# The outputs of a local-attention tile in two row halves, with V's projection between them

## The chip, the cores and the metric

The kernel runs on one core of a Trainium2 chip. The metric is the device time of one execution in microseconds (us), the median of the runs. Five engines run programs of their own and wait for each other on semaphores: TensorE (PE; its weight loads are shown apart as PEld), VectorE (DVE), ScalarE (ACT), GpSimd (POOL) and SyncE (SP), which issues the DMA transfers.

## What is computed

Two blocks with adaptive layer norm over x of 8 x 512 x 128, in float32. Block 0 is causal attention without projections and a mixture of 32 experts. Block 1 is attention with a relative bias and, as its second half, six layers of local attention with an MLP. Nearly two thirds of the time go to these six layers, and the change touches only them:

```python
# each of DEPTH = 6 layers, HEADS = 16, DIM_HEAD = 64, WINDOW = 32
q, k, v = split(shift_tokens(x) @ Wqkv, 3)
q = l2norm(q) * qs;  k = l2norm(k) * ksc
q = q * cos * scale + rotate_half(q) * sin * scale      # k likewise, with 1 / scale
sim = einsum('bhwie,bhwje->bhwij', q, k2) * 8           # a window of 32 queries sees
attn = softmax(where(mask, -max, sim))                  # its own and the previous window
x = einsum('bhwij,bhwje->bhwie', attn, v2) @ Wo + x
x = (a * gelu(gate)) @ W2 + b2 + x                      # [a, gate] = layernorm(shift_tokens(x)) @ W1 + b1
```

## The kernel before

`local_layers` runs the six layers over the 8 batch elements one after the other, 48 iterations `it`. A batch element has TT = 4 tiles of 128 tokens. The order of the work is written out by hand: each engine has a function `slot(it, t, ...)` that is called for t = 2, 3, 4, 5, four slots to an iteration. The slot of t does the scores, softmax and outputs of tile t, prepares the queries and keys of tile t + 1 and projects tile t + 2, so tiles 4 and 5 belong to the next batch element. Each engine's code for two layers is unrolled into one loop body. The slot of t = 4 also holds the layer norm of the MLP, that of t = 5 the MLP itself (`widen`, `narrow`).

TensorE's slot (L1207 to L1233) is, in this order: `scores` (mask at L1133, scores at L1138), `project_out` of the tile before (L1178), `queries` (L1088), `turn_probabilities` (transposes, L1148), `keys` (L1097), `outputs` (L1164), `vals` (V's projection, L1107), `turn_queries` (L1115), `turn_keys` (L1124), `turn_outputs` (L1171). At t = 4 `turn_normal` (L1185) follows, at t = 5 `transpose_x` (L1078) and `narrow` (L1203); at t = 5 `widen` (L1196, L1197) stands behind `vals`.

Heads go in 8 pairs: rows 0 to 63 of a tile of probabilities hold one head of the pair, rows 64 to 127 the other. Scores and outputs are small matmuls on 64 rows x 32 columns of the array, one for each pair p, row half r and window w: 64 matmuls of 64 columns. In float32 each is two MATMUL and two LDWEIGHTS records, so a tile has 128 of each. The outputs of row half r go to PSUM bank O_AT + r.

`outputs` waits for ACT's copy of the turned probabilities (`ptc`, L1301), for the residual of the tile before (`res`) and for the transfers into VB (`s_vb`). `vals` overwrites the two banks C_AT in which the queries were; it waits for ACT's squares of the queries (`sq`, L1274) and for DVE's three products with the rotary tables (`rq`, L1380 and twice L1386). 8 records of TensorE make V.

The others in a slot: DVE takes `maxima` (L1404, L1408), the residual (L1431), `sums` (L1413), the products of the queries (L1380, L1386), at t = 4 the moments (L1437, L1441), the products of the keys, `normalise` of the outputs (L1421, waits for `o`), at t = 4 `normal` (L1447), and the square sums (L1392). ACT takes roots (L1313), exp (L1297), squares (L1274), the probabilities' copy (L1301), squares again, and the copies of V (L1280), of the queries (L1285), of the keys (L1291) and of the outputs (L1306). The next slot's scores wait for the copies of the queries and keys. POOL adds and scales the rotated queries and keys (L1540, L1546). SyncE moves V into VB behind `vc` (L998, L999).

Of the kernel before, what the change touches and what calls it, by code (L numbers as in the profile page):

```python
# [24 lines left out]
TT = SEQ // 128  # L25
# [805 lines left out]
def local_layers(sb, sem, s_alone, dr, ident, identb, psum, x_out, nlayers, nbatch):  # L831

    PS = psum
    S_AT, O_AT, C_AT, D_AT = 0, 2, 4, 6

    def bank(i):
        return PS[:, i, :]
# [37 lines left out]
    VA = sb("VA", [128, 2 * TT + 1, 512])  # L875
    VB = sb("VB", [128, 2 * TT, 512])
# [6 lines left out]
    PT = sb("PT", [128, PAIRS, 128])  # L883
# [18 lines left out]
    s_vb = [sem(f"vb_filled{i}") for i in range(2)]  # L902
    NVB = 4 * 16
# [21 lines left out]
    def alone(eng):  # L925

        eng.sem_inc(s_alone, 1)
# [5 lines left out]
    def tile(eng, name, it, t, n=None):  # L934

        k = c[name]
        n = k.per if n is None else n
        eng.wait_ge(k.sem, it * (TT * k.per) + (t * k.per + k.credit + n))

    def wait(eng, name, it, n=None):  # L940

        k = c[name]
        eng.wait_ge(k.sem, it * k.per + (k.credit + (k.per if n is None else n)))

    def done(name):
        return c[name].sem
# [123 lines left out]
    def tensor_program(pe):  # L1070
# [4 lines left out]
        def transpose_x(it):  # L1075
            pe.wait_ge(s_xa, (it + 1) * 16)
            for j in range(TT):
                last = pe.transpose(XAT[:, 128 * j:128 * j + 128], XA[:, j, :], ident)  # L1078
            last.then_inc(done("xt"), 1)

        def queries(it, t, par):
            j = t % TT
            tile(pe, "vc", it, t - 1)
            if j == 0:
                wait(pe, "hid", it + (t // TT - 2))
                wait(pe, "xs", it + t // TT)
            for k in range(2):
                last = pe.matmul(bank(C_AT + k), XS[:, 128 * j:128 * j + 128], WQKV[par][:, 512 * k:512 * k + 512],  # L1088
                                 start=True, stop=True)
            last.then_inc(done("q"), 1)  # L1090

        def keys(it, t, par):
            j = t % TT
            tile(pe, "pr", it, t - 2)
            tile(pe, "kc", it, t - 2)
            for k in range(2):
                last = pe.matmul(bank(S_AT + k), XS[:, 128 * j:128 * j + 128], WQKV[par][:, INNER + 512 * k:INNER + 512 * k + 512],  # L1097
                                 start=True, stop=True)
            last.then_inc(done("k"), 1)

        def vals(it, t, par):
            j = t % TT
            tile(pe, "sq", it, t, 1)
            tile(pe, "rq", it, t)
            for m in range(2):
                for r in range(2):
                    last = pe.matmul(bank(C_AT + m)[64 * r:64 * r + 64, :], XS[:, 128 * j + 64 * m:128 * j + 64 * m + 64],  # L1107
                                     WQKV[par][:, 2 * INNER + 512 * r:2 * INNER + 512 * r + 512], start=True, stop=True)
            last.then_inc(done("v"), 1)

        def turn_queries(it, t):
            tile(pe, "nr", it, t, 1)
            tile(pe, "ptc", it, t - 1)
            for p in range(PAIRS):
                last = pe.transpose(bank(D_AT + p // 4)[:, 128 * (p % 4):128 * (p % 4) + 128],  # L1115
                                    ROT[t % 2][:, 0, 128 * p:128 * p + 128], ident)
            last.then_inc(done("qt"), 1)

        def turn_keys(it, t):
            tile(pe, "nr", it, t)  # L1120
            tile(pe, "sq", it, t + 1)
            tile(pe, "rk", it, t + 1)
            for p in range(PAIRS):
                last = pe.transpose(bank(S_AT + p // 4)[:, 128 * (p % 4):128 * (p % 4) + 128],  # L1124
                                    ROT[t % 2][:, 1, 128 * p:128 * p + 128], ident)
            last.then_inc(done("kt"), 1)

        def scores(it, t):
            j = t % TT
            tile(pe, "qc", it, t)  # L1130
            tile(pe, "kc", it, t)
            for r in range(2):
                pe.matmul(bank(S_AT + r), identb, MASKB[:, min(j, 1), :], start=True, stop=True)  # L1133
            for p in range(PAIRS):
                for r in range(2):
                    rows = slice(64 * r, 64 * r + 64)
                    for w in range(4):
                        last = pe.matmul(bank(S_AT + r)[32 * w:32 * w + 32, 64 * p:64 * p + 64], QT[rows, p, 32 * w:32 * w + 32],  # L1138
                                         KT[rows, p, 128 * j + 32 * w:128 * j + 32 * w + 64], start=False, stop=True,
                                         skip_group_check=True)  # L1140
            last.then_inc(done("sc"), 1)

        def turn_probabilities(it, t):
            tile(pe, "ex", it, t)
            if t % TT == 2:
                wait(pe, "xo", it - 1)
            for p in range(PAIRS):
                last = pe.transpose(bank(D_AT + p // 4)[:, 128 * (p % 4):128 * (p % 4) + 128],  # L1148
                                    PR[:, p, :, :].rearrange("p r c -> p (r c)"), ident)
            last.then_inc(done("pt"), 1)  # L1150

        def outputs(it, t):
            j = t % TT
            tile(pe, "ptc", it, t)
            tile(pe, "res", it, t - 1)
            pe.wait_ge(s_vb[t % 2], it * (TT // 2 * NVB) + (t // 2 + 2) * NVB)
            alone(pe)
            for p in range(PAIRS):
                for r in range(2):
                    rows = slice(64 * r, 64 * r + 64)  # L1160
                    for w in range(4):
                        g = 4 * j + w
                        v = VA[rows, g // 2 + 1, 64 * p:64 * p + 64] if g % 2 else VB[rows, g // 2, 64 * p:64 * p + 64]
                        last = pe.matmul(bank(O_AT + r)[32 * w:32 * w + 32, 64 * p:64 * p + 64], PT[rows, p, 32 * w:32 * w + 32], v,  # L1164
                                         start=True, stop=True)
            last.then_inc(done("o"), 1)

        def turn_outputs(it, t):
            tile(pe, "on", it, t)
            for p in range(PAIRS):  # L1170
                last = pe.transpose(bank(O_AT + p // 4)[:, 128 * (p % 4):128 * (p % 4) + 128],  # L1171
                                    ON[:, p, :, :].rearrange("p r c -> p (r c)"), ident)
            last.then_inc(done("ot"), 1)

        def project_out(it, t, par):
            tile(pe, "oc", it, t)
            for p in range(PAIRS):
                last = pe.matmul(bank(O_AT)[:, 0:D], OT[:, p, :], WO[par][:, p, :], start=(p == 0), stop=(p == PAIRS - 1))  # L1178
            last.then_inc(done("wo"), 1)
# [8 lines left out]
        def widen(it, par, i):  # L1188
            at, m = BLK[i]
            if i == 0:  # L1190
                tile(pe, "ptc", it, 5)
            elif i == 1:
                tile(pe, "vc", it, 7)
            else:
                wait(pe, "hid", it, 2)
            pe.matmul(GATE[i][0:m, :], W1[par][:, DI + at:DI + at + m], XN1[:], start=True, stop=True).then_inc(done("w1"), 1)  # L1196
            pe.matmul(LIN[i][0:m, :], W1[par][:, at:at + m], XN1[:], start=True, stop=True).then_inc(done("w1"), 1)  # L1197
# [9 lines left out]
        def slot(it, t, par, ahead, feed=True):  # L1207
            scores(it, t)
            if t != 4 or feed:
                project_out(it, t - 1, ahead if t == 5 else par)  # L1210
            queries(it, t + 2, ahead)
            if feed and t == 5:
                wait(pe, "xn1", it)
            turn_probabilities(it, t)
            keys(it, t + 2, ahead)
            outputs(it, t)
            vals(it, t + 2, ahead)
            if feed and t == 5:
                widen(it, par, 0)
                widen(it, par, 1)  # L1220
                wait(pe, "hid", it, 1)
            turn_queries(it, t + 1)
            if feed and t == 5:
                widen(it, par, 2)
            turn_keys(it, t + 1)
            turn_outputs(it, t)
            if feed and t == 4:
                turn_normal(it)
            if t == 5:
                tile(pe, "qc", it, 6)  # L1230
                transpose_x(it + 2)
                if feed:
                    narrow(it, par)  # L1233
# [589 lines left out]
```

## Time and profile before

| | |
|---|---|
| median of 3 runs | 5858.76 us (5856.02 to 5861.70) |
| the profiled execution's own time | 5861.58 us |
| its span | 5859.8 us |
| busy, share of the span | PE 87%, PEld 52%, DVE 70%, ACT 56%, POOL 33% |
| mean granted clock of TensorE | 0.945 of 2.4 GHz |
| DMA | 213.60 MB, mean 36 GB/s |
| instruction queue q8 | 614 packets, 10.06 MB |

The rows below are from the one profiled execution. L1164 is line 1164 of the kernel. A wait whose releaser is "issue" is time in which the engine waited for nothing that the profile shows. The ends of matmul records are modelled; their starts are measured. A granted clock of 1.00 is 2.4 GHz, 0.50 is 1.2 GHz.

### The profile page before, as it was taken

What the parts mean: (1) busy time and instruction counts of PE and PEld (TensorE: products, weight loads), DVE (VectorE), ACT (ScalarE), POOL (GpSimd) and SP (SyncE); (2) the same over time, 40 slices, a digit from 0 to 9 for tenths busy, and PEclk for the clock granted to TensorE, in tenths of its full rate; (3) what the DMA queues carried; (4) which work ended last, traced back from release to release, by engine and by line L of the source; (5) the groups of instructions that cost most, each with busy time, mean ns of one, the idle gap of its engine ahead of it and who ended that gap; (6) DMA issues with size and microseconds to landing.
All of it is one profiled execution on the core that took longest, in us unless ns stands there. A gap on an engine that the chain in (4) does not pass through costs nothing. (4 is left out here: it accounts for less than half of the span.)

```text
span 5859.8 us, 181102 instructions
## 1 busy us (share of the span) xinstructions
PE 5081.7 (87%) x73288; PEld 3075.2 (52%) x73288; DVE 4077.2 (70%) x8121; ACT 3263.3 (56%) x4469; POOL 1906.9 (33%) x1113
## 2 busy tenths in 40 slices
PE   6888888888888688899989889999989898999996
PEld 2444443444444365656656556656555565565654
DVE  4556566565655577777777677777777777777776
ACT  3444464454544466666666566666665665666664
POOL 0000000000000144444444444444444444444443
PEclk8889898898998899999999999999999999999998
DMA  2000000000000121112111211121111211121113
GB/s 94 3 7 5 3 5 3 7 5 3 7 1 7 41 62 42 45 42 65 45 39 45 61 42 43 45 61 46 42 42 42 62 42 41 45 63 42 43 42 81
DMA packets 222878, 213.60 MB, mean 36 GB/s; under 512 B 78027, under 2 KB 190942, under 8 KB 220494
## 3 DMA queue, kind: packets, MB, share of 16 engines
q1 hardware_dynamic: 222030, 201.62, 13.6%
q8 instruction: 614, 10.06, 0.7%
q14 instruction: 234, 1.92, 0.1%
HBM read 67.20 MB, written 18.94 MB: 15 GB/s over the span
## 5 line engine op out<-in xcount | busy, mean ns | idle before, releaser
L1540 POOL TENSOR_TENSOR l_ROT<-l_ROT,l_T 128x1024 f32<-128x1024 f32 x392 | 926.9, 2369 | 761.5 <-DVE l_T L1386 751.6
L1546 POOL TENSOR_TENSOR l_ROT<-l_ROT,l_RN 128x1024 f32<-128x1024 f32 x390 | 733.6, 1902 | 889.4 <-ACT l_RN L1313 889.4
L503 ACT ACTIVATE b_PR<-b_SPO,b_NB 128x128 f32<-128x128 f32 (+3 forms) x1024 | 554.8, 560 | 291.4 <-DVE b_NB L625 269.0
L625 DVE CUSTOM_DVE_ANT_0 b_SPO<-banks,b_BIAS 128x128 f32<-128x128 f32 (+3 forms) x1024 | 488.6, 486 | 225.9 <-PE banks L354 139.1
L1280 ACT ACTIVATE l_VA<-banks 128x1024 f32<-128x1024 f32 x196 | 201.0, 1025 | 660.3 <-PE banks L1107 660.3
L1264 ACT ACT_TABLE_LOAD x437 | 560.7, 1283 | 11.0 <-issue 3.3
L1380 DVE TENSOR_TENSOR l_ROT<-banks,l_ROPE 128x1024 f32<-128x1024 f32 x392 | 479.1, 1222 | 98.7 <-ACT l_SQ L1274 88.9
L1274 ACT ACTIVATE l_SQ<-banks 128x1024 f32<-128x1024 f32 x392 | 401.2, 1024 | 181.1 <-PE banks L1097 101.5
L1386 DVE TENSOR_TENSOR l_T<-banks,l_ROPE 128x512 f32<-128x512 f32 x784 | 500.8, 680 | 0.0
L365 PE MATMUL banks<-w_ident,b_PR 128*128 128x128 f32 x2560 | 447.0, 291 | 37.2 <-ACT b_PR L503 37.2
L365 PEld LDWEIGHTS banks<-w_ident,b_PR 128*128 128x128 f32 x2560 | 274.1, 141 | 363.5 <-DVE b_PT L225 113.7
L1392 DVE TENSOR_REDUCE l_SS<-l_SQ 128x16 f32<-128x1024 f32 x392 | 457.4, 1207 | 0.0
L1404 DVE TENSOR_REDUCE l_MX<-banks 128x16 f32<-128x1024 f32 x194 | 237.3, 1223 | 313.2 <-PE banks L1138 313.2
L1107 PE MATMUL banks<-l_WQKV,l_XS 128*64 128x512 f32 x1568 | 431.9, 670 | 15.3 <-issue 9.8
L1178 PE MATMUL banks<-l_WO,l_OT 128*128 128x128 f32 x3088 | 428.9, 295 | 17.8 <-issue 17.8
L808 POOL TENSOR_SCALAR b_QM<-b_QF,b_HM 128x512 f32<-128x512 f32 x64 | 44.2, 693 | 1189.9 <-ACT b_QF L495 861.5
L1178 PEld LDWEIGHTS banks<-l_WO,l_OT 128*128 128x128 f32 x3088 | 387.8, 203 | 37.9 <-issue 20.5
L1297 ACT ACTIVATE l_PR<-l_PR 128x1024 f32<-128x1024 f32 x194 | 205.0, 1057 | 338.4 <-DVE l_PR L1408 338.4
L1088 PE MATMUL banks<-l_WQKV,l_XS 128*128 128x512 f32 x784 | 384.2, 613 | 3.0 <-DVE l_XS L1372 1.8
L1164 PEld LDWEIGHTS banks<-l_VB,l_PT 64*32 64x32 f32 x12416 | 257.9, 105 | 239.0 <-issue 238.7
L1138 PE MATMUL banks<-l_KT,l_QT 64*32 64x64 f32 x24832 | 299.1, 226 | 82.7 <-issue 82.6
L1097 PE MATMUL banks<-l_WQKV,l_XS 128*128 128x512 f32 x784 | 369.1, 593 | 0.0
(195 smaller groups left out, 9774.8 us busy)
## 6 DMA issues: line engine op xcount, KB each, us to landing
l_VB<-l_VA SPq DMA_DIRECT2D x784, 128.0 KB, 2.3
l_XA<-scratch_x_work SPq DMA_DIRECT2D x51, 256.0 KB, 2.8
l_XR<-scratch_x_work SPq DMA_DIRECT2D x49, 256.0 KB, 3.4
scratch_x_work<-l_XO SPq DMA_DIRECT2D x48, 256.0 KB, 3.2
l_WQKV<-in_Wqkv SPq DMA_DIRECT2D x7, 1536.0 KB
l_XL<-l_XRES SPq DMA_DIRECT2D x193, 32.0 KB
l_XL<-l_XRES SPq DMA_DIRECT2D x193, 31.8 KB
b_PT<-scratch_ebrow SPq DMA_DIRECT2D x4, 1024.0 KB, 9.5
```

The lines of the kernel that those rows point to most:

```text
L365: last = pe.transpose(TP[u % 3][:, 128 * kt:128 * kt + 128], PR[u % NS][:, 128 * kt:128 * kt + 128], ident)
L503: act.activation(PR[u % NS][:, 0:n], SP_[u % NS][:, 0:n], ACT.Exp, bias=NBI[u % NS][:], scale=-1.0)\
L625: ve.tensor_tensor_reduce(out=SP_[u % NS][:, 0:n], in0=SC[u % NS][:, 0:n], in1=bias, scale=-1.0, scalar=3e38, op0=ALU.add, op1=ALU.min, ac ...
L1107: last = pe.matmul(bank(C_AT + m)[64 * r:64 * r + 64, :], XS[:, 128 * j + 64 * m:128 * j + 64 * m + 64], WQKV[par][:, 2 * INNER + 512 * r: ...
L1178: last = pe.matmul(bank(O_AT)[:, 0:D], OT[:, p, :], WO[par][:, p, :], start=(p == 0), stop=(p == PAIRS - 1))
L1264: act.activation(WARM[:, n:n + 1], ONE[:], (ACT.Sqrt, ACT.Exp, ACT.Gelu)[n])
L1274: act.activation(SQ[:, i, :], two(C_AT if i == 0 else S_AT).rearrange("p r c -> p (r c)"), ACT.Square)\
L1380: ve.tensor_tensor(ROT[t % 2][:, i, :].rearrange("p (h d) -> p h d", d=LD), src, ROPE[par][:, j, 2 * i].unsqueeze(1).broadcast_to([128, LH ...
L1386: ve.tensor_tensor(dst[:, :, a, :], src[:, :, 1 - a, :], ROPE[par][:, j, 2 * i + 1, 32 * a:32 * a + 32].unsqueeze(1).broadcast_to([128, LH ...
L1392: ve.tensor_reduce(SS[:, LH * i:LH * i + LH], SQ[:, i, :].rearrange("p (h d) -> p h d", d=LD), AX.X, ALU.add)\
L1540: pool.tensor_tensor(x, x, T2[:, i, :], ALU.add).then_inc(done("ad"), 1)
L1546: pool.tensor_tensor(x, x, RN[:, LH * i:LH * i + LH].unsqueeze(2).broadcast_to([128, LH, LD]), ALU.mult).then_inc(done("nr"), 1)
```

## The change

`outputs` gets a third argument, `half`. The waits stand at the head of half 0 alone, each half issues the 32 matmuls of its row half (pairs, then windows), and the semaphore `o` is raised at the end of half 1. In TensorE's `slot`, half 0 stands where the outputs stood, then comes `vals`, then half 1. Nothing else is changed: the scores and the softmax stay whole, and the number of matmuls is the same.

```diff
-        def outputs(it, t):
+        def outputs(it, t, half):
             j = t % TT
-            tile(pe, "ptc", it, t)
-            tile(pe, "res", it, t - 1)
-            pe.wait_ge(s_vb[t % 2], it * (TT // 2 * NVB) + (t // 2 + 2) * NVB)
-            alone(pe)
+            if half == 0:
+                tile(pe, "ptc", it, t)
+                tile(pe, "res", it, t - 1)
+                pe.wait_ge(s_vb[t % 2], it * (TT // 2 * NVB) + (t // 2 + 2) * NVB)
+                alone(pe)
+            rows = slice(64 * half, 64 * half + 64)
             for p in range(PAIRS):
-                for r in range(2):
-                    rows = slice(64 * r, 64 * r + 64)
-                    for w in range(4):
-                        g = 4 * j + w
-                        v = VA[rows, g // 2 + 1, 64 * p:64 * p + 64] if g % 2 else VB[rows, g // 2, 64 * p:64 * p + 64]
-                        last = pe.matmul(bank(O_AT + r)[32 * w:32 * w + 32, 64 * p:64 * p + 64], PT[rows, p, 32 * w:32 * w + 32], v,
-                                         start=True, stop=True)
-            last.then_inc(done("o"), 1)
+                for w in range(4):
+                    g = 4 * j + w
+                    v = VA[rows, g // 2 + 1, 64 * p:64 * p + 64] if g % 2 else VB[rows, g // 2, 64 * p:64 * p + 64]
+                    last = pe.matmul(bank(O_AT + half)[32 * w:32 * w + 32, 64 * p:64 * p + 64], PT[rows, p, 32 * w:32 * w + 32], v,
+                                     start=True, stop=True)
+            if half:
+                last.then_inc(done("o"), 1)
...
             keys(it, t + 2, ahead)
-            outputs(it, t)
+            outputs(it, t, 0)
             vals(it, t + 2, ahead)
+            outputs(it, t, 1)
```

## Rows read from the trace of the kernel before

**Rows 1.** Busy time by stretch (columns: PE, PEld, DVE, ACT, POOL, clock, DMA), local layers
```profile
2080.00:5800.00 3720.00, 3361.47 (x63723) 2218.93 (x63721) 2814.36 (x3918) 2308.01 (x2771) 1753.38 (x932) 0.97 0.19 48
```

**Rows 2.** Waits of TensorE, local layers (us in total, times, longest)
```profile
PE banks L1164 <- issue: 116.9, 57, 2.8
PE banks L1138 <- issue: 82.6, 44, 2.6
...
PE banks L1178 <- issue: 17.8, 17, 1.9
PE banks L1107 <- issue: 9.8, 10, 2.2
```

**Rows 3.** Timeline of TensorE, one slot of t = 2 (start us, us, what)
```profile
3715.44 0.60 PE L1133 MATMUL banks<-l_MASKB,w_identb 128*128 128x512 bf16 x2
...
3722.14 1.88 PE L1097 MATMUL banks<-l_WQKV,l_XS 128*128 128x512 f32 x4
...
3725.36 1.94 PE L1107 MATMUL banks<-l_WQKV,l_XS 128*64 128x512 f32 x8
3727.23 1.09 PE L1115 MATMUL banks<-w_ident,l_ROT 128*128 128x128 f32 x8
...
3730.44 0.38 PE L1133 MATMUL banks<-l_MASKB,w_identb 128*128 128x512 bf16 x1 [0.37 <-ACT l_KT L1291]
```

**Rows 4.** Timelines of DVE and ACT, the same slot
```profile
3723.75 1.28 DVE L1386 TENSOR_TENSOR l_T<-banks,l_ROPE 128x512 f32<-128x512 f32 x2
...
3727.45 1.21 DVE L1421 TENSOR_TENSOR l_ON<-banks,l_RS 128x1024 f32<-128x1024 f32 x1
...
3728.36 1.03 ACT L1285 ACTIVATE l_QT<-banks 128x1024 f32<-128x1024 f32 x1
```

**Rows 5.** The outputs of this slot: busy time of L1164, and its last record
```profile
3723.90:3724.20 0.30, 0.25 (x32) 0.25 (x33) 1.00 0.05 9
...
3725.22 0.22 PE L1164 MATMUL banks<-l_VA,l_PT 64*32 64x64 f32 x1
```

**Rows 6.** Two bursts of L1164 that pause: busy time to the pause, and timeline
```profile
2374.90:2376.20 1.30, 1.12 (x91) 0.97 (x92) 1.00 0.07 14
...
2857.60:2859.20 1.60, 1.47 (x127) 1.30 (x127) 1.00 0.06 13
...
2375.00 0.24 PE L1164 MATMUL banks<-l_VB,l_PT 64*32 64x64 f32 x1
...
2378.27 0.21 PE L1164 MATMUL banks<-l_VA,l_PT 64*32 64x64 f32 x1 [2.15 <-issue]
```

**Rows 7.** DMA queues (packets, MB, share of 16 engines), local layers
```profile
q8 instruction: 512, 8.39, 1.0%
```

**Rows 8.** Timeline of TensorE: slots of t = 4 with and without a pause
```profile
2272.06 0.59 PE L1133 MATMUL banks<-l_MASKB,w_identb 128*128 128x512 bf16 x2 [0.37 <-ACT l_KT L1291]
...
2283.81 1.94 PE L1107 MATMUL banks<-l_WQKV,l_XS 128*64 128x512 f32 x8
...
2288.99 0.59 PE L1133 MATMUL banks<-l_MASKB,w_identb 128*128 128x512 bf16 x2
...
3749.13 0.59 PE L1133 MATMUL banks<-l_MASKB,w_identb 128*128 128x512 bf16 x2 [0.37 <-ACT l_KT L1291]
...
3766.04 0.59 PE L1133 MATMUL banks<-l_MASKB,w_identb 128*128 128x512 bf16 x2
```

**Rows 9.** Busy time just behind a pause, all engines (clock third from the end)
```profile
3856.00:3859.00 3.00, 3.00 (x9) 0.78 (x6) 0.58 (x1) 0.23 (x1) 3.00 (x4) 0.53 0.00 0
```

**Rows 10.** Timeline of TensorE: matmuls on 32 columns in block 0
```profile
1024.49 2.36 PE L379 MATMUL banks<-b_PT,b_VP 128*32 128x512 f32 x32 [0.76 <-ACT b_PT L508]
```

**Rows 11.** Timelines of DVE and TensorE, a slot of t = 5
```profile
2299.42 1.28 DVE L1386 TENSOR_TENSOR l_T<-banks,l_ROPE 128x512 f32<-128x512 f32 x2
...
2300.75 1.94 PE L1107 MATMUL banks<-l_WQKV,l_XS 128*64 128x512 f32 x8
2302.62 1.13 PE L1196 MATMUL banks<-l_XN,l_W 128*128 128x512 f32 x2
```

## The prediction

> **What bounds the kernel now.** I read first how busy the engines are in the local layers, which are 3720 of the 5860 us: TensorE works 3361 us at a mean granted clock of 0.97, VectorE 2814 us [rows 1]. The stage is 192 slots of four kinds (t = 2, 3, 4, 5; I call them A, B, C, D), 48 of each. The chain that ended last only names the closing sum and is of no use here, so the next view is what TensorE waits for [rows 2]. The reader should see that the largest entry names no engine: 116.9 us in 57 waits inside the outputs (L1164) are put down to "issue". The scores (L1138) have 82.6 us in 44.
>
> Then one undisturbed A slot in order of time [rows 3 to 5]. It runs from 3715.44 to 3730.44, 15.0 us. keys start at 3722.14, the outputs at 3723.95 (rows 5: busy for the last 0.25 us before 3724.20), vals at 3725.36, turn_queries at 3727.23. So vals comes 1.41 us after the outputs' start, turn_queries 3.28 us after it. What follows hangs on TensorE: turn_queries ends at 3728.32, ACT's copy of the queries starts at 3728.36, the keys' copy comes next, and the 0.37 us wait of the next slot is for that copy.
>
> **The pauses.** The 128 matmul records of the outputs and their 128 weight loads are, with the scores, the densest instructions. When they pause, they pause late: after 91 matmul records in the earliest case, after 127 in the latest [rows 6]; in the timeline the other 55 lie between. A pause lasts 2.05 us in the mean, 2.8 at most [rows 2]. In the stage TensorE issued 63723 matmuls and 63721 loads [rows 1] while 512 packets of 16 KB came on the instruction queue [rows 7], one for 249 of these instructions. A burst of 256 thus nearly always holds the end of a packet. I read a pause as TensorE's sequencer waiting for its next packet: where the packet ends in the last 30% of a burst, its successor is asked for only as the burst begins, and 256 instructions are gone in 1.3 us. The Trainium skill (Runtime: NRT & Kernel Launch, "Instruction fetch mechanics") tells of refills in blocks of 256 instructions, which rows 7 bear out, and says that the pace of issue hides them, which the 57 waits of rows 2 do not bear out. Were fetching hidden, the pauses would have another cause and might stay; rival 1 gives that time.
>
> **What the change gives.** It makes of one burst two of 64 matmul records, with the 8 records of vals (1.8 us) between. The paused burst that starts at 2375.00 resumes at 2378.27 [rows 6], so the packet is there 3.3 us after the outputs' start. A packet that ends late in today's burst would be needed in the second half, which by the working below starts 2.96 us after the outputs and lasts 0.9. One that ends in the first half is the case that never pauses today. So I take all pauses of L1164 as gone, but for a few tenths, and three more at the border to vals, in the 9.8 us of L1107 [rows 2]. Counted in the timeline, 15 are in A, 15 in B, 12 in C, 18 in D. Those in C are worth nothing: a C slot with a pause (vals only 11.75 us after its start) runs from 2272.06 to 2288.99, 16.93 us, one without from 3749.13 to 3766.04, 16.91 us [rows 8], because DVE's normal (L1447) sets the end there. 48 are left. Each costs its wait, 2.05 us. It also costs clock: behind a pause the granted clock stands at 0.53 in a stretch of 3 us [rows 9], 1.2 GHz for nearly all of it. A mean of 0.97 over 3720 us is 223 us at that level; half of it, 112 us, is lost, and over some 128 pauses (57 + 44 + 17 + 10 [rows 2]) that is 0.9 us each. Gain: 48 x 2.95 = 142 us. It is 0 if the pauses stay.
>
> **What it costs.** (a) *The halves.* Today the matmuls take 2 row halves x 4 column strips of the array in turn, eight parts. The first 32 records start within 0.25 us [rows 5], under 8 ns each and so some 60 ns for each part; the rest go at 10 to 11 ns, the pace of issue. With one row half only four parts take turns. Four strips do work side by side: in L379, 32 records on strips of 32 columns, two on each strip of 512, 384, 256 and 128 columns, take 2.36 us, hence 2560 columns per strip at 0.83 ns plus a tail [rows 10]. 64 columns are 53 ns, with a little between two records 56: a record needs 56 / 4 = 14 ns, and a half 64 x 14 = 0.90 us. Bounds: 0.64 us (today's mean of 10 ns stays) and 1.27 us (a half lasts as long as the first to the last start of today's burst, 3723.95 to 3725.22). I take 0.90, since the quick start already feeds each half of the array at this rate.
> (b) *A new wait.* vals waits for the products of the queries (L1386), which end at 3725.03, 1.08 us after the outputs' start [rows 4]. Today the burst hides that. The first half, 0.90 us and 0.10 for the change of shape (3725.22 to 3725.36 less the last record's 53 ns), ends at 1.00, so vals starts at about 1.15. Behind it in TensorE's queue stand the second half and all that follows. The price lies between 0 and 0.3 us and nothing is gained by it; I take 0.15, as the products' end leaves it.
> (c) *Two more changes of shape*, 0.1 us each, are in the spacings used here.
> A and B: vals at 1.15, the second half 1.81 later (keys to outputs, 3722.14 to 3723.95), turn_queries 1.00 later: 3.96 against 3.28. ACT's copy of the queries no longer follows on copy_values, -0.03: 0.65 us. For 96 slots 62 us.
> C: TensorE has the pause's 2 us to spare, so 0.65 costs nothing. Without that cover it would be 48 x 0.65 = 31 us.
> D: exp comes later here, the products end at 2300.70, vals starts at 2300.75 already and the MLP's first matmul at 2302.62 [rows 11]. vals stays, and the second half now lies behind it: 1.81 + 1.00 for 1.87, +0.94 us. 48 x 0.94 = 45 us.
> (d) *The later end of the outputs.* normalise (L1421) starts at 3727.45, 3.50 us after the outputs' start [rows 4]; the second half ends at 3.9, so DVE starts it 0.5 us later. turn_outputs, which needs it, comes 0.65 later itself, and so do the scores that DVE takes next: nothing. In C the moments stand before it. If DVE were short of time there, it would be up to 0.5 us a slot.
> (e) copy_values and SyncE's transfers to VB come some 0.25 us earlier in A to C; nobody reads them before the outputs of two slots on: nothing.
> The Trainium skill (TensorEngine Tiling (Array Packing), "Tiling Modes") says that a change of tiling mode drains the array. Rows 3 and 5 show 0.1 us for it; were it 0.24 us, a whole record, A, B and D would pay 0.28 more, 40 us.
> Cost: 62 + 45 = 107 us. With halves of 0.64 us it is 0.43 in A and B and 0.68 in D, 74 us; with 1.27 us it is 1.32 and 1.36, 192 us.
>
> **Sum.** -142 + 107 = -35 us. The profiled execution took 5861.6 us, 1.8 more than its span of 5859.8; the median of the runs, 5858.8, is 0.05% below. 5858.8 - 35 = 5824 us.
>
> **Rivals.** 1. *The pauses stay* (slower). The request for the next packet follows the number of instructions issued, and they move into the second half: 5858.8 + 107 = 5966 us; if half of them stay, 5895. Slower begins when fewer than 36 of the 48 go. For it: the 44 pauses of the scores show that a dense burst can pause wherever a packet ends late. Against: nearly 3 us now lie ahead of the second half. 2. *The halves last 1.27 us* (slower): 5858.8 - 142 + 192 = 5909 us. Against it: rows 5 and 10. 3. *The halves last 0.64 us* and a pause is worth 3.3 us: 5858.8 - 158 + 74 = 5775 us. 4. *Nothing to measure*: gain and cost meet, which needs an error of only 35 us in either.
>
> **How the numbers follow.** Forecast 5824 (5790 to 5848): 0.52. Rival 1 in full 0.10, in half 0.10. Rival 2: 0.08. Rival 3: 0.10. Rival 4: 0.10. Within 0.2%, 12 us, is about what a measurement of this kernel can't tell from no change. Faster 0.62, same 0.10, slower 0.28. The range for 8 in 10 leaves out rival 1 in full and the far ends of 2 and 3: 5778 to 5905.
>
> **What would show it.** Right: the "issue" waits of the outputs fall from 57 to a few and the scores' stay near 44; an undisturbed A slot lasts 15.65 us, a C slot 16.9; vals starts 1.15 us after the outputs, and turn_queries 1.0 us after the second half. Wrong: "issue" waits in the second half; a C slot beyond 17 us; halves of 0.64 or 1.27 us; a lower clock where nothing pauses.

## The result, and the profile after

The changed kernel takes 5764.26 us (median of 4 runs, 5760.37 to 5768.90) against 5857.68 us: a ratio of 0.9839, 95% interval 0.9823 to 0.9854, 93 us faster. The prediction was 5824 us (5778 to 5905). The direction was right; the gain is nearly three times the forecast one, and the time lies below the range. The profiled execution took 5762.9 us, its span is 5761.1.

Throughout, the "sum of the slots" is from the first mask record of TensorE in the layers (L1133) to the last: 191 slots, 3716 us before and 3619 after. "Undisturbed" is the median of the slots in which nothing pauses for over 1 us. Slots are numbered from 0 and include the two ahead of the loop; TensorE's loop body holds 64 slots and is run three times, so that slot 17 of a repeat is number 17, 81 or 145. In the traces of all kernels but before, the first of the two mask records of every slot is missing: a slot is counted there from the second to the second, and the wait of 0.37 us ahead of it reads 0.59.

What TensorE waits for in the local layers of the changed kernel (us in total, times, longest), and the busy time of the same stretch. They answer to [rows 2] and [rows 1]:

```profile
PE banks L1133 <- ACT l_KT L1293: 56.6, 96, 0.6
PE banks L1138 <- issue: 52.8, 34, 2.1
...
PE banks L1179 <- issue: 13.4, 15, 1.4
...
2080.00:5700.00 3620.00, 3365.28 (x63512) 2281.02 (x63685) 2821.48 (x3915) 2301.84 (x2769) 1755.55 (x932) 0.99 0.20 49
```

The 57 "issue" waits of the outputs and the 10 of vals are gone: neither line has an entry any more. The scores' are not where the prediction left them: 34 for 44, 52.8 us for 82.6. And the granted clock is 0.99 for 0.97. Within the slots the trace has 62 stretches at 1.2 GHz before, 225 us, and 11 after, 41 us. Each of the 62 begins within 1.6 us of the end of a pause of over 1 us; of 113 such pauses 51 have no such stretch behind them.

An undisturbed A slot (t = 2) of TensorE, from its second mask record, which is missing here, at 3753.43 to 3769.17. It answers to [rows 3 to 5]:

```profile
3759.90 1.88 PE L1097 MATMUL banks<-l_WQKV,l_XS 128*128 128x512 f32 x4
3761.72 0.24 PE L1164 MATMUL banks<-l_VB,l_PT 64*32 64x64 f32 x1
...
3762.60 0.22 PE L1164 MATMUL banks<-l_VA,l_PT 64*32 64x64 f32 x1
3762.85 1.94 PE L1107 MATMUL banks<-l_WQKV,l_XS 128*64 128x512 f32 x8
3764.71 0.24 PE L1164 MATMUL banks<-l_VB,l_PT 64*32 64x64 f32 x1
...
3765.59 0.22 PE L1164 MATMUL banks<-l_VA,l_PT 64*32 64x64 f32 x1
3765.74 1.09 PE L1115 MATMUL banks<-w_ident,l_ROT 128*128 128x128 f32 x8
...
3769.17 0.38 PE L1133 MATMUL banks<-l_MASKB,w_identb 128*128 128x512 bf16 x1 [0.59 <-ACT l_KT L1293]
```

The 64 records of a half start within 0.88 us, vals 1.13 after the outputs, turn_queries 1.03 after the second half: 15.74 us for 15.00. A D slot (t = 5), for [rows 11]:

```profile
3739.12 1.94 PE L1107 MATMUL banks<-l_WQKV,l_XS 128*64 128x512 f32 x8 [0.35 <-DVE l_T L1388]
...
3742.01 1.12 PE L1197 MATMUL banks<-l_XN,l_W 128*128 128x512 f32 x2
```

vals to `widen` is 2.89 us for 1.87: the second half now lies there. By slots, in us, all 191 (undisturbed medians; in brackets how many slots have a pause of over 1 us in the outputs, and in the scores; the 18 of D before are 15 in the outputs and 3 at the border to vals):

| slot | before | after | sum before | sum after |
|---|---|---|---|---|
| A, t = 2 | 15.00 (15, 2) | 15.74 (0, 0) | 780.3 | 763.6 |
| B, t = 3 | 14.91 (15, 12) | 15.65 (0, 5) | 817.1 | 774.2 |
| C, t = 4 | 16.92 (12, 13) | 16.94 (0, 15) | 867.4 | 851.8 |
| D, t = 5 | 24.61 (18, 14) | 25.86 (0, 8) | 1251.2 | 1229.0 |

The undisturbed D slots of the kernel before lie between 23.6 and 25.0 us, so that this median is known to 0.2 us at best; e5 gives 24.83.

### The profile page after: what moved, and what is told of

Same layout as the page of the kernel before. It is cut to its first block and busy times, and to the rows that moved or that the text cites. A ratio compares the mean times of both kernels' runs of the same rounds, so it can differ in the third digit from the quotient of the medians.

```text
span 5761.1 us, 180908 instructions
## 1 busy us (share of the span) xinstructions
PE 5085.2 (88%) x73094; PEld 3139.4 (54%) x73288; DVE 4085.1 (71%) x8121; ACT 3259.5 (57%) x4469; POOL 1909.0 (33%) x1113
## 5 line engine op out<-in xcount | busy, mean ns | idle before, releaser
L1164 PEld LDWEIGHTS banks<-l_VB,l_PT 64*32 64x32 f32 x12416 | 363.5, 107 | 332.8 <-issue 332.6
L1164 PE MATMUL banks<-l_VB,l_PT 64*32 64x64 f32 x12416 | 426.6, 217 | 25.8 <-ACT l_PT L1303 25.6
L1164 PE MATMUL banks<-l_VA,l_PT 64*32 64x64 f32 x12416 | 426.0, 218 | 0.0
L1179 PE MATMUL banks<-l_WO,l_OT 128*128 128x128 f32 x3088 | 410.7, 287 | 13.7 <-issue 13.4
L1107 PE MATMUL banks<-l_WQKV,l_XS 128*64 128x512 f32 x1568 | 381.1, 607 | 26.7 <-DVE l_T L1388 21.8
L1179 PEld LDWEIGHTS banks<-l_WO,l_OT 128*128 128x128 f32 x3088 | 371.1, 196 | 33.7 <-issue 16.2
L1088 PE MATMUL banks<-l_WQKV,l_XS 128*128 128x512 f32 x784 | 375.7, 602 | 3.0 <-DVE l_XS L1374 1.8
```

Of the source, the lines that this page charges most:

```text
L1164: last = pe.matmul(bank(O_AT + half)[32 * w:32 * w + 32, 64 * p:64 * p + 64], PT[rows, p, 32 * w:32 * w + 32], v, start=True, stop=True)
```

## The experiments

Each ran beside the kernel before on the same chip; medians in us. "Outputs" and "scores" are TensorE's issue waits in these lines from 2080 to 5700 us (times / us; in the kernel before to 5800 us, where its layers end). The layers of e1, e4, e6 and e10 end 100 us or more later than that; in all of their layers the outputs have 57, 48, 112 and 48 waits. A and D are undisturbed slots, "1.2 GHz" the time at that level within the slots.

| kernel | median | ratio to before, 95% | outputs | scores | A | D | 1.2 GHz |
|---|---|---|---|---|---|---|---|
| before | 5857.7 | | 57 / 117 | 44 / 83 | 15.00 | 24.6 | 225 |
| the change | 5764.3 | 0.9823 to 0.9854 | 0 | 34 / 53 | 15.74 | 25.9 | 41 |
| e1 halves together | 5916.0 | 1.0076 to 1.0127 | 54 / 95 | 43 / 80 | 15.40 | 24.4 | 263 |
| e2 pairs 4, 4 | 5736.7 | 0.9775 to 0.9838 | 0 | 41 / 65 | 15.50 | 25.6 | 48 |
| e3 pairs 5, 3 | 5745.7 | 0.9780 to 0.9831 | 4 / 1 | 45 / 78 | 15.37 | 25.5 | 85 |
| e4 before, shifted | 5866.9 | 1.0009 to 1.0033 | 46 / 102 | 34 / 65 | 15.00 | 24.6 | 198 |
| e5 aligned | 5587.0 | 0.9538 to 0.9570 | 0 | 8 / 5 | 14.99 | 24.8 | 10 |
| e6 aligned late | 5990.1 | 1.0221 to 1.0255 | 106 / 214 | 47 / 76 | none | 24.9 | 311 |
| e7 the change, shifted | 5807.7 | 0.9904 to 0.9939 | 3 / 5 | 36 / 62 | 15.74 | 25.9 | 72 |
| e8 pairs 6, 2 | 5779.8 | 0.9870 to 0.9903 | 26 / 24 | 51 / 91 | 15.13 | 25.2 | 126 |
| e9 the change, aligned | 5723.2 | 0.9781 to 0.9825 | 0 | 25 / 41 | 15.74 | 25.9 | 44 |
| e10 aligned, scores late | 5910.7 | 1.0111 to 1.0152 | 46 / 93 | 48 / 96 | 14.99 | none | 201 |
| e11 the same, the change | 5819.7 | 0.9958 to 0.9984 | 0 | 38 / 61 | 15.74 | 25.9 | 27 |

The median of the kernel before was 5853.1 beside e1 to e4, 5847.2 beside e5 to e8, and 5838.7 beside e9 to e11.

### e1: the row halves without vals between

```diff
             outputs(it, t, 0)
+            outputs(it, t, 1)
             vals(it, t + 2, ahead)
-            outputs(it, t, 1)
```

> The two row halves stand back to back and vals follows them: the new order of the matmuls without the work between. Theory (the pauses go because the packet that is awaited has time to land while vals runs): here nothing lies between, the 256 instructions go in 2 x 0.88 = 1.8 us, the packet is there 3.3 us after the outputs' start as before, so the pauses stay, some 50 of them in the outputs, of about 1.6 us instead of 2.05 (the burst itself is 0.5 us longer). Undisturbed A and B slots last 0.4 to 0.5 us longer than before, the scores' pauses stay near 44, and the time is 5858 + 96 x 0.45 - 48 x 0.4 = some 5880 us (5860 to 5900). Rival (the order by row halves or its slower pace of issue does away with the pauses by itself): no pauses in the outputs, 5858 - 180 + 43 = some 5720 us.

```profile
PE banks L1166 <- issue: 94.6, 54, 2.5
PE banks L1138 <- issue: 79.8, 43, 2.4
```

The outputs' line is L1166 here. The pauses stay, in every slot in which they were before (19 in each repeat of 64) and in no other. So neither the order by row halves nor its slower pace removes them; vals between the halves does. The time was 36 us above the forecast: the pauses became shorter, 1.75 us for 2.05, but not the slots that have one. The A slots with a pause are 18.65 us long in the median against 18.57 before, and the slots without one +0.40.

### e2 and e3: a split by pairs of heads

```diff
+        PARTS = {0: [(p, r) for p in range(4) for r in range(2)], 1: [(p, r) for p in range(4, PAIRS) for r in range(2)]}
...
+            for p, r in PARTS[part]:
+                rows = slice(64 * r, 64 * r + 64)
```

Part 0, vals, part 1, with the waits ahead of part 0 and the semaphore behind part 1. e3 has 5 in the place of 4.

> Two parts of 64 records again with vals between, but split by the pairs of heads (0 to 3, then 4 to 7), so that both row halves of the array take turns in each part. Theory (the cost of the change is mostly the pace of a single row half, 14 ns a record against 8 to 10): a part lasts 0.55 to 0.65 us instead of 0.88, the second part starts still about 3 us after the first, an undisturbed A slot lasts 15.4 us against 15.74 and D 25.5 against 25.86, and no pause stands in the outputs. The time is 5764 - 144 x 0.33 = some 5716 us (5700 to 5735). Rival (a part's length comes from the new entry into it, not from the row half): parts of 0.88 us and 5764 us as with row halves.

> The split by pairs, at 5 and 3: first part 160 instructions, second 96. Theory (a packet that ends within the first 182 instructions after a wait never pauses TensorE, and the 1.8 us of vals cover the rest): no pause in the outputs, and since the products of the queries end 1.08 us after the outputs' start, a first part of 0.7 to 0.8 us costs vals nothing, while the second is shorter by 0.15 us than in the split at 4: A 15.25 us, and some 5700 us (5685 to 5725). Rival (the share of the burst that lies ahead counts, not the number of instructions): some pauses come back, 5 to 15 of them in the first part or at its border, 5730 us or more.

A part of 64 records starts within 0.64 us with both row halves in turn, and within 0.88 with one: 10 against 14 ns for a record. The undisturbed A slot is 0.24 us shorter than with row halves, which is just that; vals starts at 1.13 us in all versions (in e3 too, where the first part lasts 0.82), since it waits for the products. No pause is left in the outputs of either. Both miss their forecast, by 21 and 46 us, with what the forecast took as given: the scores' pauses, 34 in the changed kernel, are 41 and 45 here, for 44 before the change. At this alignment, then, their number falls with the row halves and not with the split by pairs; e7 and e11 ask the same at others.

### e4: the kernel before, 128 instructions later

```diff
+        for _ in range(128):
+            alone(pe)
         layers(pe, next_weights, body)
```

> The kernel before with 128 empty instructions of TensorE (increments of an idle semaphore) ahead of the six layers. They do no work; all packets of 256 instructions end 128 instructions earlier in the work that follows. Theory (a pause stands where a packet ends late in a burst of 256 instructions): the pauses of the outputs leave the slots in which they were and stand in others, in each repeat of 64 slots in those numbered 16, 19, 25, 28, 31, 34, 40, 43, 45, 46, 48, 57, 58, 60, 63, and those of the scores in 19, 21, 22, 24, 27, 33, 36, 39, 42, 51, 53, 54, 56; their number stays near 50 and 44 and the time within 10 us of 5858. Rival (a pause belongs to its slot: its data, its semaphores or a transfer of that moment): the same slots pause as before, in each repeat 17, 18, 27, 29, 30, 32, 41, 42, 44, 47, 50, 56, 59, 61, 62.

Slots 82 and 98, both A; first the kernel before, then e4:

```profile
3637.78 0.60 PE L1133 MATMUL banks<-l_MASKB,w_identb 128*128 128x512 bf16 x2
...
3649.55 0.21 PE L1164 MATMUL banks<-l_VA,l_PT 64*32 64x64 f32 x1 [2.05 <-issue]
...
3656.63 0.38 PE L1133 MATMUL banks<-l_MASKB,w_identb 128*128 128x512 bf16 x1 [0.37 <-ACT l_KT L1291]
...
3944.29 0.60 PE L1133 MATMUL banks<-l_MASKB,w_identb 128*128 128x512 bf16 x2
...
3959.29 0.38 PE L1133 MATMUL banks<-l_MASKB,w_identb 128*128 128x512 bf16 x1 [0.38 <-ACT l_KT L1291]
```

```profile
3654.81 0.38 PE L1133 MATMUL banks<-l_MASKB,w_identb 128*128 128x512 bf16 x1
...
3669.80 0.38 PE L1133 MATMUL banks<-l_MASKB,w_identb 128*128 128x512 bf16 x1 [0.59 <-ACT l_KT L1293]
...
3963.70 0.38 PE L1133 MATMUL banks<-l_MASKB,w_identb 128*128 128x512 bf16 x1
...
3976.59 0.31 PE L1164 MATMUL banks<-l_VB,l_PT 64*32 64x64 f32 x1 [3.44 <-issue]
...
3984.91 0.38 PE L1133 MATMUL banks<-l_MASKB,w_identb 128*128 128x512 bf16 x1 [0.59 <-ACT l_KT L1293]
```

The pause leaves the one slot for the other. Not one of the 64 slots pauses in its outputs in both kernels. Of the 15 slots named, 13 paused, each in every repeat of the loop. My list came from the trace; with the instructions counted in the program, every pause of the kernel before stands where it should: all slots whose packet ends 182 or more instructions behind the outputs' wait pause, 19 in each 64, and no other. In e4 that count adds slots 2, 13 and 14, which paused. Two (19 and 48, at 188) did not: TensorE had just paused in their project_out. Three paused beside the count: 11 and 40, where the packet ends with the burst, and 33, a D slot, at 172. Of the 13 slots named for the scores seven paused in every repeat, and four others did; here too, but for the first slot of the loop, none is a slot in which the scores paused before. So a pause belongs to the place of the packet's end, not to the slot. The time is 14 us above that of the kernel before beside it, and the added steps themselves took some 19 us, once.

### e5 and e6: aligned by filler

```diff
+        def fill(n):
+            for k in range(n // 4):
+                w = k % 4
+                rows = slice(64 * (k // 4 % 2), 64 * (k // 4 % 2) + 64)
+                pe.matmul(bank(D_AT + k // 4 % 2)[32 * w:32 * w + 32, 0:64], ident[rows, 0:32], ident[rows, 0:64], start=True, stop=True)
+            if n % 4:
+                pe.matmul(bank(D_AT)[:, 0:128], identb, identb, start=True, stop=True)
...
+            if t == 3:
+                alone(pe)
+                fill(52)
+            if t == 4 and not feed:
+                fill(222)
             turn_probabilities(it, t)
```

and `alone(pe)`, `fill(40)` in `turn_normal`, behind its first wait. e6 has `fill(146)` in the place of `fill(222)`. By the count above an iteration has 2722 instructions, and the 94 added ones make it 2816, which is 11 x 256.

> The kernel before, outputs whole and in their old place, with filler: 52 instructions (13 small matmuls into a bank that is free) and one semaphore step in each slot of t = 3, 40 and one in each of t = 4, and 222 once ahead of the layers. They do no useful work. By their count every iteration is a multiple of 256 instructions, and no packet ends in the last 30% of a burst of outputs or of scores (but for the scores of t = 2, in which such an end never paused). Theory (the end of a packet late in a burst is the whole cause, and costs what the trace puts beside it): hardly a pause in the outputs and the scores; the clock near 1.00; A 15.0, B 15.2 to 15.4, C 16.9, D 24.6 us, so a sum of slots near 48 x 71.9 + 25 = 3475 against 3716 us: 5853 - 241 = some 5610 us (5585 to 5650). Rival (packets only shift the pauses to another place, or more instructions cost as much as the pauses): the pauses are found elsewhere and the time is 5800 us or more.

> The same filler in the loop, but 146 instead of 222 instructions once ahead of it: all packets end 76 instructions later in each burst. Now in every iteration a packet ends late in the outputs of t = 2 and t = 3 and in the scores of t = 5. Theory: 48 pauses in each of these three places and none elsewhere. By the trace of before an A or B slot with a pause is 3.4 us longer, a D slot with one in the scores 1.0 us: 5610 + 96 x 3.4 + 48 x 1.0 = some 5985 us (5930 to 6040), by 146 instructions that differ in nothing but their number. Rival (the pauses in A and B are worth their wait alone, 2.05 us): some 5610 + 197 + 48 = 5855 us.

All issue waits of TensorE in e5 in the local layers, and its busy time from 2080 to 5400 us (clock third from the end):

```profile
PE banks L1133 <- issue: 5.7, 2, 2.9
PE banks L1138 <- issue: 5.4, 8, 1.9
...
2080.00:5400.00 3320.00, 3136.22 (x63109) 2101.02 (x63276) 2702.33 (x3768) 2225.65 (x2666) 1688.95 (x894) 1.00 0.21 51
```

e5 takes 5587 us, 260 us or 4.5% less than before, with more instructions and the outputs whole. The sum of its slots is 3446 against 3716 us, and but for four slots at the ends of the loop each kind is at its undisturbed length in the mean: A 15.05, B 15.24, C 16.94, D 24.85 us. The 270 us are the price of all pauses in these layers, less 16 us that B's filler costs (0.33 x 48) and 11 in D (24.83 for 24.61). The scores of A have their packet's end at 187 to 193 here in every iteration, and but for the loop's first slot they have no pause of over 1 us. It is the fastest kernel of this study. It was 23 us below the forecast.

e6, issue waits, and A slot 82 with its pause (it starts at 3716.03):

```profile
PE banks L1164 <- issue: 214.2, 106, 3.7
PE banks L1138 <- issue: 76.3, 47, 2.5
...
3727.28 0.21 PE L1164 MATMUL banks<-l_VB,l_PT 64*32 64x64 f32 x1 [1.79 <-issue]
...
3727.66 3.11 PE L1107 MATMUL banks<-l_WQKV,l_XS 128*64 128x512 f32 x8
3730.70 1.55 PE L1115 MATMUL banks<-w_ident,l_ROT 128*128 128x128 f32 x8
...
3734.59 0.38 PE L1133 MATMUL banks<-l_MASKB,w_identb 128*128 128x512 bf16 x1 [0.59 <-ACT l_KT L1306]
...
3728.50:3732.00 3.50, 3.50 (x14) 1.54 (x11) 3.34 (x5) 1.02 (x1) 1.83 (x1) 0.54 0.02 5
```

76 instructions fewer, once, ahead of the layers make it 403 us slower than e5. The outputs of A pause in 48 of 48 slots, those of B in 43, the scores of D in 46; unforeseen, so do the outputs of D in 21, with their packet's end at 172; at 169, in the later iterations, they do not. (The row of waits ends at 5700 us and so counts fewer.) This slot shows what a pause is worth in A when the clock falls behind it. It is 18.57 us long for 14.99: 3.57 us, of which the wait is 1.79. The rest is clock: behind the pause it stands at 0.54, 1.2 GHz, and vals takes 3.11 us for 1.94, turn_queries 1.55 for 1.09. That is 1.2 and 0.5 us. The clock falls behind 31 of the 48 pauses of A; the slots with that pause alone are 18.34 us long in the mean, 3.35 us above the undisturbed ones.

By the means or medians of such slots one pause in the outputs costs 2.4 us in B (102 us over 43; the packet ends at 253 to 248 of 256), and 4.3 us in D (29.93 us with both pauses, 25.59 with the scores' alone), and one in the scores of D 0.8.

The Trainium skill (Runtime: NRT & Kernel Launch, "Instruction fetch mechanics") has the pace of issue hide the fetching of instructions. e5 against e6 does not bear that out for bursts like these.

### e7: the changed kernel, 128 instructions later

Its edit is that of e4.

> The changed kernel with 128 empty instructions of TensorE ahead of the layers (some 19 us once, by the first trace of this kind). Theory (the two halves with vals between stand at any position of the packets): no pause in the outputs again, and the scores pause in the slots in which they did in the shifted kernel before, fewer than its 34, as in the unshifted pair (44 and 34): some 27. 5764 + 19 - 15 = some 5768 us (5750 to 5790). Rival (that the change found no pause was the luck of its position): 10 or more pauses in the outputs and 5800 us or more.

```profile
PE banks L1138 <- issue: 61.5, 36, 2.2
PE banks L1179 <- issue: 20.6, 16, 2.7
PE banks L1164 <- issue: 4.8, 3, 2.4
```

The halves pause in one slot of 64 (number 34, 47 instructions into the second half; in e4 this slot had the longest waits, 3.2 to 4.3 us), so the change does not rest on the one alignment. But it is 5808, not 5768 us, and so lies where the rival put the time, without the rival's pauses. Against e4, its own partner, it gains 59 us (1.0%), by the slots 54: the scores' pauses do not fall here (36, and 34 in e4), and e4 had 48 waits in the outputs to lose, where before had 57. So some 35 of the change's 93 us belong to where the packets happened to end. The scores' pauses do not stay in their slots either: slot 56, with the packet's end at 191, pauses in all three repeats here and in none in e4, and slots 27 and 59 (192 and 173) do once, while slots 7, 39 and 51 pause in two repeats for e4's three.

### e8: pairs 6 and 2

Its edit is that of e2 with 6 in the place of 4.

> The outputs split by pairs at 6 and 2: the first part is 192 instructions long, 10 more than the earliest position at which a packet's end has been seen to pause, and vals follows. Theory (the number of instructions between the wait and the packet's end decides): by the count of instructions a packet ends within those 10 in three slots of each 64 (numbers 17, 50 and 61, at 182, 185 and 189), so 9 pauses in the outputs, in these slots and in no others. An undisturbed A slot lasts some 15.3 us, and the time is near that of the split at 5 and 3: 5745 us (5725 to 5765), with 40 to 46 pauses in the scores. Rival (the share of a part decides, or a part's length): pauses in several more slots, or none.

Slot 50, which starts at 2987.11:

```profile
2998.52 0.24 PE L1166 MATMUL banks<-l_VB,l_PT 64*32 64x64 f32 x1 [1.93 <-issue]
2998.74 3.60 PE L1107 MATMUL banks<-l_WQKV,l_XS 128*64 128x512 f32 x8
```

The waits over 1 us in the outputs are nine, in slots 17, 50 and 61 of each repeat, behind 182, 185 and 189 instructions: the number of instructions behind the wait decides, to the instruction, not the share of a part. The other 17 waits under this line are short, 4 us in all; at the border to vals there are 15 more, 11 us in all, five of them over 1 us. Here all of vals runs at the low clock, 3.60 us for 1.94. The time, 5780, was 35 us above the forecast, with 51 pauses in the scores and, at 126 us, 78 more at 1.2 GHz than e2; 25 of the 33 stretches at 1.2 GHz follow pauses in the scores, and six those in the outputs. Why the scores pause more often here than in e2 was not asked.

### e9: the change on top of e5

> The change (row halves with vals between) on top of the aligned kernel, with the same filler. Without pauses the change can gain nothing, so this measures its cost alone. Theory (the cost stands as the undisturbed slots show it: A and B +0.74, C 0, D +1.2 us): 5587 + 96 x 0.74 + 48 x 1.2 = some 5716 us (5700 to 5730), no pauses in outputs or scores. By the prediction's own cost term, 107 us, it would be 5694. Rival (part of the cost arises only beside pauses or a low clock): 5670 us or less.

5723.2 us, 136 above e5 (measured on two chips: against the kernel before beside each, e5 gains 260 us and e9 115, a difference of 145); the sum of the slots is 136 longer too: A 34.7, B 31.2, C 0.6, D 69.5. The undisturbed slots give +0.75, +0.64, 0.01 and +1.03, 116 us in all. The other 20 are pauses: the scores of D pause in 21 slots, with the packet's end at 167 to 161, where in e5 none did, and such a slot is 0.95 us longer. So without pauses to remove, this change is a loss of 2.4%, and it lowers the point from which D's scores pause.

### e10 and e11: the scores' pauses, with whole outputs and with row halves

The kernels e5 and e9 with 52 instructions in the place of 222.

> The aligned kernel with 52 instead of 222 instructions once ahead of the loop, outputs whole. Packets end late in the scores of t = 3 (at 212 to 205) and in the outputs of t = 4 (at 204 to 197) in every iteration, and shortly behind the scores of t = 4. Theory: 48 pauses in the scores of t = 3, each worth some 3.5 us, and 48 in the outputs of t = 4, worth under 1 us: 5587 + 168 + 35 = some 5790 us (5760 to 5830). Its partner is the next kernel, the same with row halves.

> Row halves with vals between, in the alignment of the kernel just before it. The outputs of t = 4 should no longer pause. Open is the scores of t = 3: with the packet's end at 195 to 222 they paused in 9 of 9 slots of the kernel before and in 2 of 9 of the changed one. If row halves remove pauses in the scores by themselves (the slot ahead of them ends later), fewer than 24 of 48 pause here, and the time is below 5587 + 129 + 24 x 3.5 = 5800 us, some 5740; if that fall was an accident of the one alignment, all 48 pause and it is 5587 + 129 + 168 = some 5885 us.

e10, then e11:

```profile
PE banks L1138 <- issue: 95.8, 48, 2.6
PE banks L1164 <- issue: 92.9, 46, 2.5
PE banks L1178 <- issue: 53.9, 46, 1.6
PE banks L1107 <- issue: 53.1, 46, 1.5
```

```profile
PE banks L1138 <- issue: 61.1, 38, 2.1
...
PE banks L1179 <- issue: 25.3, 47, 1.1
```

e10 is 120 us above its forecast, since two more places pause that I had not priced: project_out, where the packet ends 17 to 12 instructions behind the scores of C, and vals, 10 to 5 behind the outputs of D, each 46 times for 1.2 us. For the question asked it serves: the scores of B pause in 48 of 48 slots with whole outputs, and in 37 with row halves in the profiled execution (which is the fastest of that kernel, 22 us below its median, so that more may pause in the others). With 37 pauses and 5820 us it lies between the two outcomes that were foreseen, fewer than 24 and some 5740 us, or 48 and 5885 us. A pause is shorter, too, 1.6 us for 2.0 over all entries, and a B slot with one is 2.0 us longer than one without, for 3.2 in e10. The transfer of the packet that the scores of B wait for starts 0.83 us after their first record in e10 and 0.47 in e11 (medians; 0.80 and 0.50 in B and C of the kernel before and the changed one). So row halves do relieve the scores of B, in part; but in e9 they add pauses in the scores of D, and at e7's alignment they remove none on balance. Why the request goes out earlier was not settled.

## Why the prediction came out as it did

**The mechanism** was right. The "issue" waits are TensorE waiting for its next packet of instructions, a late end of a packet decides (e4, e8), and work between the halves covers it (e1). The trace of the kernel before says so directly: each of its 111 pauses of over 1 us, the two at the scores' mask left out, ends 2.2 to 3.2 us after a packet of q8 begins to move, 2.5 in the median, and the packet that a burst of outputs waits for begins to move 0.76 us after the burst's first record. The outputs' pauses are gone from 57 to none, and those at the border to vals with them.

**(a) The halves**: 0.90 forecast, 0.88 measured. The bounds 0.64 and 1.27 were not reached; 0.64 is what two row halves in turn need (e2). **(b) The new wait**: vals at 1.15 forecast, 1.13 measured. **(c)** turn_queries 1.00 forecast, 1.03 measured; the second half came 1.87 us after vals for 1.81. Hence A 15.74 for 15.65, and C 16.94 for 16.9. **D**: +0.94 forecast, +1.03 by e9 against e5 (the medians of before and after differ by 1.25, but see above how far the first is known). In all 71 + 1 + 49 = 121 us for 107 (0.74 x 96 in A and B, 1.03 x 48 in D), and 116 in e9. This term was 9 to 14 us too small, by 0.09 us a slot.

**The gain** was the step that failed: "48 x 2.95 = 142 us" forecast, and 97 + 121 = 219 by the sums of the slots. The term had three parts wrong. The prices are excesses over the undisturbed slot, as means of the slots of the kernel before that have this pause and no other.

- *One price for all slots, and none for C.* The 2.95 us are right for A in the mean (2.96; 17.96 for 15.00) and near for B (2.72). But a pause costs 4.2 us in D, 28.84 for 24.62, and 0.9 in C, 17.82 for 16.92: the 16.93 of [rows 8] was one C slot, and the mean of all with a pause would have told. So the outputs' pauses come to 15 x 2.96 + 15 x 2.72 + 12 x 0.9 + 18 x 4.2 = 172 us for 142.
- *The clock behind a pause.* I spread the clock lost over all 128 pauses alike, 0.9 us each, which gives 43 us to the 48. It is not spread alike: the clock falls behind 37 of the 60 pauses in the outputs and at their border, and behind 25 of the others. In A a slot with a pause is 18.8 us long where it falls and 17.1 where it does not, so the same pause costs 3.8 or 2.1 us. In D, where it costs most, it falls behind 15 of 18. With the change 184 of the 225 us at 1.2 GHz are gone, which is 92 us of work at the full clock for the 43. These are part of the prices above and below, not a further gain.
- *The scores' pauses.* I had them stay at 44, and so gave them nothing. They fell to 34: those of over 1 us in B from 12 to 5, in D from 14 to 8, while C has 15 for 13. Those that are left cost less, too: 2.95 us in B for 3.57, 2.44 in C for 3.16 and 0.85 in D for 1.03. That is 58 for 98 us, a gain of 40. That row halves relieve the scores of B is shown (e10, e11), how much depends on the alignment (e7: no fewer than in e4), and why is open.

172 and 40 leave 7 us of the 219 without a name, less than the 0.2 us in each D slot by which the undisturbed one is uncertain.

**The rivals.** Rival 1, the pauses stay, is what e1 makes of it: 5916 us. In the changed kernel nothing of it is seen. Rival 2 falls with the 0.88 us. Rival 3 came nearest with 5775 us, by half of the right reason: a pause in A, B or D is worth 3.35 us in the mean, while the halves stay at 0.88. The range ended at 5778 since no case had both a dearer pause and fewer of them in the scores. Slower was not far off either: the same edit loses 136 us where the packets end well (e9 against e5).

## What to carry to other kernels

Where TensorE waits for "issue" late in a burst of small matmuls, count instructions: find where the packets of 256 end, and whether the pauses move when a number of instructions is put ahead once. If they do, align the loop (94 filler instructions an iteration were worth 4.5% here) before any work is reordered, since a reordering pays its cost in every slot and finds a gain only in some. And compare two orders at more than one alignment: a difference of 1 to 2% can be the packets' alone, and e5 and e6 differ by 7%.

## What the runs showed of the hardware

- In the outputs TensorE paused wherever its packet ended 182 or more instructions behind the wait ahead of them (all 57 slots of the kernel before; in e4 two slots at 188 did not, just behind a pause in their project_out), and nowhere below 182 in that kernel, e5 and e8 (in e5 it ended at 174 to 180 in all 48 B slots). For D's outputs the point was between 169 and 172 (e4, e6).
- For the scores of B to D it was 184 in the kernel before, but in e3 and e8 two slots paused at 175 to 181, in e7 one at 173, and in e9 those of D at 161 to 167, in 21 of 48 slots. The scores of A did not pause for over 1 us with the end at 183 to 251, but for the loop's first slot. The point thus depends on what stands ahead of the wait, and is not a constant.
- Behind 62 of 113 pauses of over 1 us in the kernel before, the clock stood at 1.2 GHz for 3.6 us in the mean. A float32 vals that ran wholly at this level took 3.60 us for 1.94 (e8).
- 64 x 32 matmuls of 64 columns in float32 start every 14 ns a record with one row half and every 10 ns with both in turn; between the second half and turn_queries, 128 x 128, lie 0.15 us.
- 128 increments of a semaphore by TensorE took some 19 us, 0.15 us each (the longest wait of e4 under L1133, 19.4 us), where filler matmuls take 10 to 14 ns a record.
